# A graph-attention and mixture-of-experts kernel: Wh from a second, column-wise load of x instead of from a normalised and turned copy

## The chip, the cores and the metric

The kernel runs on one core of a Trainium2 chip. The metric is the device time of one execution in microseconds (us). Before the change three runs gave 1003.52, 1007.54 and 1007.66 us, a median of 1007.54 us.

## The reference, cut to what matters

x is 128 graphs of 64 nodes with 256 features, so 8192 rows of 256; adj is 128 x 64 x 64.

```python
h = layernorm(x)                       # (x - mean) / sqrt(var + 1e-5), over the 256 features
Wh = h @ W                             # W: 256 x 256
e = leaky_relu(e_i[:, :, None] + e_j[:, None, :])      # e_i = Wh @ a1, e_j = Wh @ a2
attention = softmax(where(adj == 0, -1e9, e), axis=2)
x = x + elu(attention @ Wh)
xf = layernorm(x)                      # the second norm
logits = xf @ gate_w.T                 # 8 experts, the best two of each row, softmax of the two
routed = sum over the two of weight * w2[e] @ silu(w1[e] @ xf)
shared = (silu(xf @ sg_gate.T) * (xf @ sg_up.T)) @ sg_down.T
out = x + routed + shared
```

## The kernel before

The program has two parts, one after the other. **part_a** does the attention, the second norm, the choice of experts, the shared network, and writes the rows of xn2 to their expert's region in DRAM. **part_b** reads those regions in tiles of 256 rows and does the experts' network. The change is in part_a alone.

part_a works on 16 groups (NG) of 512 rows, that is of 4 tiles (GT) of 128. It is a pipeline written out by hand: each engine runs `body(i, slot)` for i from -3 to 18, and in round i each stage works on another group. U = i+3 is the first norm and its transposition, X = i+2 is Wh, Y = i+1 is the scores and the softmax, V = i is the attention, the elu and the second norm's statistics, Q = i-1 is xn2, its transposition and the logits, F = i-2 (Z on VectorE) is the gate and up products and the choice of experts, R = i-3 is the down product. Rounds 4 to 11 are a loop of two passes over four rounds, the others are written out. Every engine works its own list strictly in order, and semaphores tie the lists together, so a wait holds back everything behind it on that engine.

The first norm of group U takes this way: SyncE loads x_sb (L291); VectorE takes the statistics (`stats1_of`, L718 to L730), after the placing of rows (`place`) and ahead of `softmax_out`; GpSimd makes rstd and shift = -mean*rstd from them (`layer_norm`, L354 to L368: four small instructions); ScalarE writes xn = x*rstd + shift in four instructions (`normed`, L412); TensorE turns xn in two sets of four transposes through the PSUM bank ps_T (`turn`, L555), one set between the third and fourth pair of gate and up products, one after the last pair, at the end of the round; ScalarE copies each set to xnT (L443). One round later TensorE makes the four tiles of Wh, two 128x128 by 128x258 products each, into the one bank ps_W (`wh_tile`, L541), and ScalarE copies each out (`keep_wh`, L428) before the next may start. w_ext is W with two columns more, W @ a1 and W @ a2 (`extend_weights`, L684). ps_T also serves the transposes of xn2.

The order of TensorE in a round is: the score product (L600), attend 0 (L550), down 0 (L588), attend 1, Wh tile 0, down 1, the prefixes of the experts' counts (L530 to L534), Wh tile 1, turn of xn2 half 0, gate and up 0 (L563), turn of xn2 half 1, gate and up 1, turn of the attention weights (L635), Wh tile 2, the logits (L645), gate and up 2, Wh tile 3, turn of xn half 0, gate and up 3, turn of xn half 1. attend 1 writes the bank that attend 0 wrote, and so waits for VectorE's first `relu` (L797), which adds x to relu(z); it reads x from x_again, a second load of the same rows. In each round VectorE begins with the scores: the mask from adj (L836), the sum (L838), leaky relu (L845) and so on, with steps of the choice of experts between them, and then the first relu. It ends the round with `diag` (L700), `hidden` 3 (L827) and `hid_low` 3 (L831) of the shared network. GpSimd's round is the first norm's numbers, the row numbers (L386), five scatters (L374), the second norm's numbers, three scatters, and the cast xT_h of the transposed xn2 (L401). VectorE needs that cast for xT_l (`split_x`, L820), and gate and up 0 needs both.

Of the kernel before, what the change touches and what calls it, by code (L numbers as in the profile page):

```python
# [25 lines left out]
P = 128  # L26
# [41 lines left out]
def gat_moe(nc, x, adj, W, a, gate_wT, experts, shared, out):  # L68
# [44 lines left out]
def part_a(nc, top, sem, v):  # L113
    x, adj, W, a, gate_wT = v["x"], v["adj"], v["W"], v["a"], v["gate_wT"]
# [11 lines left out]
    with ExitStack() as ctx:  # L126
# [30 lines left out]
        x_sb = sb("x_sb", [P, 2, GT, D])  # L157
        x_again = sb("x_again", [P, 2, GT, D])
# [9 lines left out]
        shift1 = sb("shift1", [P, 2, GT])  # L168
        shift2 = sb("shift2", [P, 2, GT])
        prod1 = sb("prod1", [P, GT])  # L170
        prod2 = sb("prod2", [P, GT])
        xn = sb("xn", [P, GT, D])
        xnT = sb("xnT", [P, KD, TG])
# [53 lines left out]
        ps_T = psum("ps_T", [P, TG])  # L227
        ps_W = psum("ps_W", [P, 512])
# [10 lines left out]
        names = ("a_const a_const2 a_wload a_wext mv1_ready ln1_ready xn_ready xnT_ready xnT_copied wh_ready "  # L239
# [8 lines left out]
        for n in "a_xin a_again a_adjin scattered".split():  # L248
            S[n] = [sem(n + "_even"), sem(n + "_odd")]
# [23 lines left out]
        def _(sp):  # L273
            sp.dma_start(x_sb[:, 0], one(x_g, 0)).then_inc(S["a_xin"][0], 32)
            sp.dma_start(w_ext[:, :, 0:D], W.rearrange("(k p) f -> p k f", p=P)).then_inc(S["a_wload"], 16)
            sp.dma_start(a_rows[:], a.rearrange("(o s f) u -> o s (f u)", o=1, s=2).to_broadcast([P, 2, D])).then_inc(S["a_wload"], 16)
            sp.dma_start(x_sb[:, 1], one(x_g, 1)).then_inc(S["a_xin"][1], 32)
            sp.dma_start(gw[:], gate_wT).then_inc(S["a_wload"], 16)
            sp.dma_start(s_raw.rearrange("p m c -> p (m c)"), shared).then_inc(s_loaded, 16)
            for g in range(2):  # L280
                sp.dma_start(adj_sb[:, g], one(adj_g, g)).then_inc(S["a_adjin"][g], 32)
                sp.dma_start(x_again[:, g], one(x_g, g)).then_inc(S["a_again"][g], 32)

            sp.dma_start(w_first[:], experts[:, 0, WC:2 * WC]).then_inc(w_first_loaded, 16)

            def body(i, slot):
                par = slot % 2
                if inside(i + 4, NG) and inside(i + 2, NG):

                    sp.wait_ge(S["xn_ready"], i + 3)  # L290
                    sp.dma_start(x_sb[:, par], one(x_g, i + 4)).then_inc(S["a_xin"][par], 32)  # L291
# [29 lines left out]
        def _(pool):  # L321
# [8 lines left out]
            ch.step(pool.memset(ones_b[:], 1.0))  # L330
# [995 lines left out]
```

## Time and profile before

| | |
|---|---|
| three runs | 1003.52, 1007.54, 1007.66 us |
| the profiled execution | 996.17 us, its span 994.5 us |
| busy share: TensorE, weight loads, VectorE, ScalarE, GpSimd | 90, 83, 67, 55, 48% |
| granted TensorE clock, mean | 0.97 of full |
| part_a | from 0 to about 540 us of the span |
| part_b | from about 540 us on |
| moved by DMA | 96.4 MB, 97 GB/s |

The profile is one execution, 11.4 us shorter than the median of the runs. Matmuls are pipelined: the duration of a record is longer than the distance to the next one, so what a matmul costs TensorE is read from the distance between starts. A float32 matmul leaves two records here, a transpose one. The label xn in the trace stands for both xn and xn2, because numbers in names are left out.

### The profile page before, as it was taken

The page shows a single profiled execution, that of the slowest core. Times are in us where ns is not written, and L with a number is a line of the kernel's source. Part 1 is how long each engine was busy: PE and PEld are TensorE (multiplying, and loading weights), DVE is VectorE, ACT ScalarE, POOL GpSimd, SP SyncE. Part 2 cuts the span into 40 slices and gives each one's busy share as a digit, 9 for nine tenths or more (in the row PEclk, how much of TensorE's full clock was granted, in tenths as well). Part 3 has the DMA queues.
Part 4 walks back from the last instruction along what each step waited for, and adds up shares of the span by engine and source line. Part 5 has one row for each costly group of instructions (what it writes and reads, how often), then busy time and mean ns, then how long its engine had stood idle before and what let it go on. Part 6 is the DMA issues. An engine that isn't in the chain of part 4 may idle for free. (4 is left out here: it accounts for less than half of the span.)

```text
span 994.5 us, 21584 instructions
## 1 busy us (share of the span) xinstructions
PE 895.9 (90%) x6348; PEld 821.1 (83%) x6349; DVE 663.6 (67%) x1471; ACT 542.2 (55%) x926; POOL 473.4 (48%) x472
## 2 busy tenths in 40 slices
PE   3588999999898998999885999999999999999994
PEld 2457778787787877878774999999999999999993
DVE  2747877667766677777564896666666666666661
ACT  3455555655455646545431666666666666666660
POOL 3223334553245543434452897555555555555553
PEclk9868999999999999999997999999999999999997
DMA  6212542233232322211136547555555555555543
GB/s 222 74 61 85 187 160 92 88 112 98 65 113 70 107 75 81 88 58 68 66 116 174 177 76 111 96 87 86 88 86 94 93 86 90 86 86 86 88 66 40
DMA packets 85480, 96.41 MB, mean 97 GB/s; under 512 B 15280, under 2 KB 79024, under 8 KB 85296
## 3 DMA queue, kind: packets, MB, share of 16 engines
q1 hardware_dynamic: 58832, 59.74, 20.4%
q0 software_dynamic: 26592, 36.00, 20.2%
q8 instruction: 27, 0.44, 0.2%
q14 instruction: 29, 0.24, 0.1%
HBM read 48.63 MB, written 47.07 MB: 96 GB/s over the span
## 5 line engine op out<-in xcount | busy, mean ns | idle before, releaser
L1127 POOL DMA_INDIRECT out_rows<-y_sb,rows x142 | 225.3, 1587 | 188.0 <-DVE y_sb L1230 135.1
L374 POOL DMA_INDIRECT regions<-xn,scatter_row x128 | 130.9, 1022 | 96.8 <-DVEq L45 51.5
L1161 ACT ACTIVATE hid<-ps_H 128x512 f32<-128x512 f32 x142 | 84.9, 598 | 162.8 <-PE ps_H L1258 160.1
L1280 PE MATMUL ps_Y<-w_hi,hT_hi 128*128 x568 | 164.8, 290 | 1.8 <-DVE y_sb L1230 1.8
L1198 DVE TENSOR_TENSOR hT_lo<-hid,hT_hi 128x512 fp32r<-128x512 f32 x142 | 108.7, 766 | 83.0 <-ACT hT_hi L1168 82.8
L1258 PE MATMUL ps_H<-xT_hi,up_hi 128*128 128x256 f32 x568 | 159.7, 281 | 2.9 <-DVE xT_lo L1215 2.9
L1258 PE MATMUL ps_H<-xT_hi,up_lo 128*128 128x256 f32 x568 | 159.2, 280 | 0.0
L1280 PE MATMUL ps_Y<-w_hi,hT_lo 128*128 x568 | 158.9, 280 | 0.0
L1258 PE MATMUL ps_H<-xT_lo,up_hi 128*128 128x256 f32 x568 | 158.9, 280 | 0.0
L1280 PE MATMUL ps_Y<-w_lo,hT_hi 128*128 x568 | 158.9, 280 | 0.0
L1258 PEld LDWEIGHTS ps_H<-xT_hi,up_hi 128*128 128x128 f32 x568 | 107.6, 189 | 3.6 <-DVE xT_lo L1215 3.5
L1280 PEld LDWEIGHTS ps_Y<-w_hi,hT_hi 128*128 128x128 f32 x568 | 107.3, 189 | 2.7 <-issue 2.7
L1258 PEld LDWEIGHTS ps_H<-xT_hi,up_lo 128*128 128x128 f32 x568 | 107.7, 190 | 0.0
L1258 PEld LDWEIGHTS ps_H<-xT_lo,up_hi 128*128 128x128 f32 x568 | 107.7, 190 | 0.0
L1280 PEld LDWEIGHTS ps_Y<-w_hi,hT_lo 128*128 128x128 f32 x568 | 107.4, 189 | 0.0
L1280 PEld LDWEIGHTS ps_Y<-w_lo,hT_hi 128*128 128x128 f32 x568 | 107.2, 189 | 0.0
L1204 DVE TENSOR_TENSOR up_lo<-up_raw,up_hi 128x1024 fp32r<-128x1024 f32 x71 | 92.0, 1296 | 22.5 <-ACT up_hi L1154 22.5
L361 POOL TENSOR_SCALAR var_eps<-mv 128x4 f32<-128x4 f32 x32 | 7.1, 223 | 197.3 <-DVE mv L729 193.8
L588 PE MATMUL ps_D<-s_hi,hidT_h 128*128 128x256 f32 x256 | 79.7, 311 | 11.9 <-DVE hidT_l L831 9.3
L1168 ACT CAST hT_hi<-hid 128x512 fp32r<-128x512 f32 x142 | 89.0, 627 | 2.3
L827 DVE TENSOR_TENSOR hidT<-ps_U,gate 128x512 f32<-128x512 f32 x64 | 44.2, 690 | 69.1 <-PE ps_U L563 53.7
L1154 ACT CAST up_hi<-up_raw 128x1024 fp32r x71 | 75.2, 1059 | 12.6 <-issue 12.5
(172 smaller groups left out, 2115.4 us busy)
## 6 DMA issues: line engine op xcount, KB each, us to landing
rows<-regions SPq DMA_DIRECT2D x71, 265.0 KB
x_sb<-in_x SPq DMA_DIRECT2D x16, 512.0 KB
x_again<-in_x SPq DMA_DIRECT2D x16, 512.0 KB
out_rows<-x SPq DMA_DIRECT2D x16, 512.0 KB
up_raw<-in_experts SPq DMA_DIRECT2D x8, 512.0 KB, 7.6
w_lo<-in_experts SPq DMA_DIRECT2D x7, 512.0 KB, 7.1
regions<-zero_rows SPq DMA_DIRECT2D x9, 265.0 KB, 6.2
out_rows<-y_sb,rows POOLq DMA_INDIRECT x142, 3.9
```

The costliest lines, as they stand in the source:

```text
L361: ch.step(pool.tensor_scalar(var_eps[:], mv[:, par, :, 1], EPS, None, ALU.add))
L374: pool.indirect_dma_start(out=regions, out_offset=bass.IndirectOffsetOnAxis(ap=scatter_row[:, par, c:c + 1], axis=0), in_=xn2[:, slot, c % ...
L588: last = pe.matmul(ps_D[:, t], lhs[:, k, col], rhs[:, 2, k * D:(k + 1) * D], start=(n == 0), stop=(n == 3 * KH - 1))
L827: dve.tensor_tensor(hidT[:, b % 2], ps_U[:], gate[:, b % 2], ALU.mult).then_inc(S["hid_ready"], 1)
L1127: pool.indirect_dma_start(out=out, out_offset=bass.IndirectOffsetOnAxis(ap=rows[:, slot, t, D + E:DX].bitcast(U32), axis=0), in_=y_sb[:, s ...
L1154: act.copy(up_hi[:, par], up_raw[:, bass.ds(base, WC)]).then_inc(S["uphi_ready"], 1)
L1161: act.activation(hid[:, ks], ps_H[:, ks], ACT.Silu).then_inc(S["silu_ready"], 1)
L1168: act.copy(hT_hi[:, par, ks], hid[:, ks]).then_inc(S["hhi_ready"], 1)
L1198: dve.tensor_tensor(hT_lo[:, par, ks], hid[:, ks], hT_hi[:, par, ks].bitcast(F32), ALU.subtract).then_inc(S["hlo_ready"], 1)
L1204: dve.tensor_tensor(up_lo[:, par], up_raw[:, bass.ds(base, WC)], up_hi[:, par].bitcast(F32), ALU.subtract).then_inc(S["uplo_ready"], 1)
L1258: last = pe.matmul(ps_H[:, b], lhs[:, par, col], rhs[:, par, k], start=(n == 0), stop=(n == 3 * KD - 1))
L1280: last = pe.matmul(ps_Y[:, t, 0:D], lhs[:, 1 - par, k, t * P:(t + 1) * P], rhs[:, bass.ds(base + k * D, D)], start=(n == 0), stop=(n == 3 ...
```

## The change

A second array with the columns of x on the partitions is made ahead of the launch and given to the kernel (in_x_cols). TensorE multiplies it as it is, without norm. That works because h @ W = rstd * (x - mean) @ W, and (x - mean) @ W = x @ (W - the mean of each column of W), the mean being over the 256 rows of W. So W is centred once at the start (colsum by a matmul with ones, two VectorE instructions), and rstd is applied when ScalarE copies Wh out of PSUM. xn, xnT, shift1, both turns of xn and their copies go. x itself is loaded once into four buffers, for the statistics and for relu, where it was loaded twice. The banks ps_T and ps_W become ps_R[0] and ps_R[1]; Wh tiles 0 and 2 and half 0 of xn2 use the first, tiles 1 and 3 and half 1 the second. On TensorE Wh tile 0 goes ahead of attend 1, on ScalarE its copy ahead of the second elu exponential, and on VectorE stats1_of goes behind hidden 0. SyncE's first loads are put in another order.

```diff
-        ps_T = psum("ps_T", [P, TG])
-        ps_W = psum("ps_W", [P, 512])
+        ps_R = [psum(f"ps_R{n}", [P, 512]) for n in range(2)]
...
-            sp.dma_start(x_sb[:, 0], one(x_g, 0)).then_inc(S["a_xin"][0], 32)
-            sp.dma_start(w_ext[:, :, 0:D], W.rearrange("(k p) f -> p k f", p=P)).then_inc(S["a_wload"], 16)
+            sp.dma_start(w_ext[:, :, 0:D], W.rearrange("(k p) f -> p k f", p=P)).then_inc(S["a_win"], 16)
+            sp.dma_start(x_sb[:, 0], one(x_g, 0)).then_inc(S["a_xin"][0], 64)
+            sp.dma_start(xT_sb[:, 0], x_cols[:, 0]).then_inc(S["a_xTin"][0], 32)
             sp.dma_start(a_rows[:], a.rearrange("(o s f) u -> o s (f u)", o=1, s=2).to_broadcast([P, 2, D])).then_inc(S["a_wload"], 16)
...
                 if inside(i + 3, NG) and inside(i + 1, NG):
+
+                    sp.wait_ge(S["wh_ready"], (i + 2) * GT)
+                    sp.dma_start(xT_sb[:, 1 - par], one(x_cols, i + 3)).then_inc(S["a_xTin"][1 - par], 32)
 
                     sp.wait_ge(S["centred_ready"], i + 2)
                     sp.dma_start(adj_sb[:, 1 - par], one(adj_g, i + 3)).then_inc(S["a_adjin"][1 - par], 32)
-                if inside(i + 2, NG) and inside(i, NG):
+                if inside(i + 4, NG) and inside(i, NG):
 
                     sp.wait_ge(S["relu_ready"], (i + 1) * 2)
-                    sp.dma_start(x_again[:, par], one(x_g, i + 2)).then_inc(S["a_again"][par], 32)
+                    sp.dma_start(x_sb[:, slot], one(x_g, i + 4)).then_inc(S["a_xin"][slot], 64)
...
+            def spread_of_x(g, par):
+
+                pool.wait_ge(S["mv1_ready"], g + 1)
+                wait_if(pool, S["wh_copied"], (g - 1) * GT)
+                wait_if(pool, S["ln1_ready"], g)
+                hold(pool, S["pool_held"])
+                pool.tensor_scalar(var_eps1[:], mv1[:, par, :, 1], EPS, None, ALU.add).then_inc(S["c_ln1"], 1)
+                pool.wait_ge(S["c_ln1"], g + 1)
+                hold(pool, S["pool_held"])
+                pool.tensor_tensor(rstd1[:, par], var_eps1[:], half[:], ALU.pow).then_inc(S["ln1_ready"], 1)
...
                 if t == 0:
-
+                    act.wait_ge(S["ln1_ready"], X + 1)
+
+                    wait_if(act, S["z_ready"], (X - 2) * 2 + 1)
+                elif t == 2:
                     wait_if(act, S["z_ready"], (X - 1) * 2)
-                act.copy(wh[:, par, t], ps_W[:, 0:WX]).then_inc(S["wh_copied"], 1)
+                act.activation(wh[:, par, t], ps_R[t % 2][:, 0:WX], ACT.Identity, scale=rstd1[:, par, t:t + 1]).then_inc(S["wh_copied"], 1)
...
-                if hasU:
-
-                    wait_if(act, S["xnT_ready"], U * 2)
-                    normed(U, x_sb[:, 1 - par], xn, 1 - par, rstd1, shift1, "ln1_ready", "xn_ready")
...
+            def wh_tile(X, par, t, hasQ):
+                if t == 0:
+                    pe.wait_ge(S["a_xTin"][par], through(X, par, 16))
+
+                if t < 2:
+                    wait_if(pe, S["wh_copied"], X * GT + (t - 1))
+                elif hasQ:
+                    pe.wait_ge(S["xn2T_copied"], (X - 3) * 2 + (t - 1))
+                else:
+                    pe.wait_ge(S["wh_copied"], X * GT + (t - 1))
                 for k in range(KD):
-                    last = pe.matmul(ps_W[:, 0:WX], xnT[:, k, t * P:(t + 1) * P], w_ext[:, k],
+                    last = pe.matmul(ps_R[t % 2][:, 0:WX], xT_sb[:, par, k, t * P:(t + 1) * P], w_ext[:, k],
                                      start=(k == 0), stop=(k == KD - 1))
...
+            def turn(Q, src, k, hasX):
+
+                if hasX:
+                    pe.wait_ge(S["wh_copied"], (Q + 3) * GT + (k + 1))
+                elif Q + 3 == NG:
+                    pe.wait_ge(S["wh_copied"], NG * GT)
+                else:
+                    pe.wait_ge(S["xn2T_copied"], Q * 2 + (k - 1))
...
+                if isinstance(i, int) and i == -2:
+                    pe.wait_ge(S["a_win"], 16)
+                    for k in range(KD):
+                        last = pe.matmul(ps_G[:, 0:D], ones_f[:], w_ext[:, k, 0:D], start=(k == 0), stop=(k == KD - 1))
+                    last.then_inc(S["colsum_ready"], 1)
+                    pe.wait_ge(S["a_wext"], 1)
...
+                if hasX:
+                    wh_tile(X, par, 0, hasQ)
                 if hasV:
                     attend(V, par, 1)
...
-                if hasU:
-                    pe.wait_ge(S["xn_ready"], U + 1)
...
-                    turn(xn, 0, "xnT_ready")
                 if hasF:
                     gate_and_up(F, par, 3)
-                if hasU:
-                    pe.wait_ge(S["xnT_copied"], U * 2 + 1)
-                    turn(xn, 1, "xnT_ready")
...
+                dve.wait_ge(S["colsum_ready"], 1)
+                for k in range(KD):
+                    ch.step(dve.scalar_tensor_tensor(out=w_ext[:, k, 0:D], in0=ps_G[:, 0:D], scalar=-1.0 / D, in1=w_ext[:, k, 0:D],
+                                                     op0=ALU.mult, op1=ALU.add))
...
-                if hasU:
-                    stats1_of(U, 1 - par)
                 if hasY:
                     softmax_out(Y)
...
+                if hasU:
+                    stats1_of(U, 1 - par, (slot + 3) % 4)
                 if hasV:
                     stats2_of(V, par, slot)
...
+        "in_x_cols": x.reshape(B * N // 512, 512, KD, P_).transpose(3, 0, 2, 1),
```

## Rows read from the trace of the kernel before

**Rows 1.** Busy time of each engine by stretch: PE, PEld, DVE, ACT, POOL, clock, DMA.

```profile
150.00:200.00 50.00, 45.86 (x279) 39.88 (x278) 34.37 (x92) 29.10 (x56) 24.12 (x31) 1.00 0.28 90
700.00:800.00 100.00, 100.00 (x862) 100.00 (x862) 65.53 (x99) 62.99 (x102) 52.04 (x34) 1.00 0.52 87
```

**Rows 2.** Waits, 130 to 460 us: total, times, longest.

```profile
PE ps_Z L550 <- DVE relu_x L797: 18.2, 11, 3.1
```

**Rows 3.** Timeline, one steady round: start, length, engine, line, [idle before <- releaser].

```profile
319.19 1.13 PE L550 MATMUL ps_Z<-wh,probsT 128*128 128x256 f32 x4 [1.61 <-DVE relu_x L797]
320.16 1.03 PE L541 MATMUL ps_W<-w_ext,xnT 128*128 128x258 f32 x4
...
325.42 0.48 PE L563 MATMUL ps_G<-xT_h,s_hi 128*128 128x512 f32 x1
...
330.50 0.69 DVE L827 TENSOR_TENSOR hidT<-ps_U,gate 128x512 f32<-128x512 f32 x1
...
340.87 0.51 POOL L368 TENSOR_SCALAR shift<-prod 128x4 f32<-128x4 f32 x1 [0.20 <-POOL prod L365]
...
342.69 0.60 PE L555 MATMUL ps_T<-ident,xn 128*128 128x128 f32 x4
...
343.12 0.60 PE L600 MATMUL ps_P<-ej_diag,same_graph 128*128 128x256 f32 x2
...
344.46 0.69 DVE L831 TENSOR_TENSOR hidT_l<-hidT,hidT_h 128x512 fp32r<-128x512 f32 x1 [0.82 <-ACT hidT_h L455]
345.07 1.32 DVE L836 TENSOR_SCALAR mask<-adj_sb 128x256 f32<-128x256 int32 x1
345.18 1.05 POOL L401 CAST xT_h<-xn2T 128x1024 fp32r<-128x1024 f32 x1
...
349.06 1.13 PE L550 MATMUL ps_Z<-wh,probsT 128*128 128x256 f32 x4 [1.61 <-DVE relu_x L797]
```

**Rows 4.** A group by line, 130 to 460 us: busy, mean ns of one.

```profile
L724 DVE BATCH_NORM_STATS2 stats<-x_sb 128x6 f32<-128x256 f32 x36 | 12.7, 414 | 2.4 <-DVE scatter_row L788 2.4
```

**Rows 5.** Timeline, round 13, the first without a group U.

```profile
408.59 1.13 PE L550 MATMUL ps_Z<-wh,probsT 128*128 128x256 f32 x4 [1.60 <-DVE relu_x L797]
...
430.93 0.70 PE L600 MATMUL ps_P<-ej_diag,same_graph 128*128 128x256 f32 x2 [0.37 <-DVE ej_diag L700]
...
432.77 0.29 DVE L836 TENSOR_SCALAR mask<-adj_sb 128x256 f32<-128x256 int32 x1
...
435.73 1.13 PE L550 MATMUL ps_Z<-wh,probsT 128*128 128x256 f32 x4 [0.37 <-DVE relu_x L797]
```

**Rows 6.** Timeline, round 3: VectorE beside GpSimd's cast, and attend 1.

```profile
102.47 1.93 DVE L831 TENSOR_TENSOR hidT_l<-hidT,hidT_h 128x512 fp32r<-128x512 f32 x1 [0.83 <-ACT hidT_h L455]
102.79 1.05 POOL L401 CAST xT_h<-xn2T 128x1024 fp32r<-128x1024 f32 x1
...
107.28 0.91 PE L550 MATMUL ps_Z<-wh,probsT 128*128 128x256 f32 x3 [0.77 <-DVE relu_x L797]
```

**Rows 7.** Timeline, the start: rounds -2 to 1, the end of the reductions first.

```profile
12.07 0.06 DVE L692 MEMSET leaky<- 128x1 f32 x1
...
16.20 2.06 PE L541 MATMUL ps_W<-w_ext,xnT 128*128 128x258 f32 x4 [0.77 <-ACT xnT L443]
...
26.48 0.60 PE L600 MATMUL ps_P<-ej_diag,same_graph 128*128 128x256 f32 x2
...
48.75 1.11 PE L635 MATMUL ps_P<-ident,block_probs 128*128 128x128 f32 x4 [2.97 <-DVE block_probs L714]
...
54.02 1.12 PE L555 MATMUL ps_T<-ident,xn 128*128 128x128 f32 x4
...
56.72 1.06 PE L600 MATMUL ps_P<-ej_diag,same_graph 128*128 128x256 f32 x2
```

**Rows 8.** Timeline at 258 us, round 8.

```profile
258.13 1.13 PE L550 MATMUL ps_Z<-wh,probsT 128*128 128x256 f32 x4 [3.14 <-DVE relu_x L797]
```

**Rows 9.** Busy time by engine in the stretch behind it.

```profile
260.00:262.00 2.00, 2.00 (x10) 1.81 (x9) 2.00 (x6) 0.92 (x3) 0.00 (x0) 0.50 0.29 66
```

More of the change, by code:

```diff
@@ L65, in wait_if, with gat_moe @@
         eng.wait_ge(sem, value)
-def gat_moe(nc, x, adj, W, a, gate_wT, experts, shared, out):
+def gat_moe(nc, x, x_cols, adj, W, a, gate_wT, experts, shared, out):
     T, D = x.shape
@@ L113, in part_a @@
 def part_a(nc, top, sem, v):
-    x, adj, W, a, gate_wT = v["x"], v["adj"], v["W"], v["a"], v["gate_wT"]
+    x, x_cols, adj, W, a, gate_wT = (v[k] for k in ("x", "x_cols", "adj", "W", "a", "gate_wT"))
     T, D, N, E, KD, GT, TG, NG = (v[k] for k in ("T", "D", "N", "E", "KD", "GT", "TG", "NG"))
@@ L237, in part_a @@
         E_TOT = E_TOT[:, 0:E]
-        names = ("a_const a_const2 a_wload a_wext mv1_ready ln1_ready xn_ready xnT_ready xnT_copied wh_ready "
+        names = ("a_const a_win a_wload a_wext colsum_ready mv1_ready ln1_ready wh_ready "
                  "wh_copied diag_ready score_ready score_read centred_ready exp_ready probs_ready probsT_ready "
@@ L247, in part_a @@
         S = {n: sem(n) for n in names.split()}
-        for n in "a_xin a_again a_adjin scattered".split():
+        S["a_xin"] = [sem(f"a_xin_{n}") for n in range(4)]
+        for n in "a_xTin a_adjin scattered".split():
             S[n] = [sem(n + "_even"), sem(n + "_odd")]
@@ L435, in keep_xn2T @@
                     wait_if(act, S["xlo_ready"], Q)
-                act.copy(xn2T[:, k], ps_T[:]).then_inc(S["xn2T_copied"], 1)
-            def keep_xnT(U, par, k):
-                act.wait_ge(S["xnT_ready"], U * 2 + (k + 1))
-                if k == 0:
-                    wait_if(act, S["wh_ready"], U * GT)
-                act.copy(xnT[:, k], ps_T[:]).then_inc(S["xnT_copied"], 1)
+                act.copy(xn2T[:, k], ps_R[k][:]).then_inc(S["xn2T_copied"], 1)
             def silu(F, b):
@@ L606, in body @@
                     down(R, 0)
+                if hasX:
+                    wh_tile(X, par, 0, hasQ)
                 if hasV:
                     attend(V, par, 1)
[L609 to L613 removed]
                 if hasR:
@@ L627, in body @@
                 if hasQ:
-                    pe.wait_ge(S["xn2T_copied"], Q * 2 + 1)
-                    turn(xn2[:, (slot + 3) % 4], 1, "xn2T_ready")
+                    turn(Q, xn2[:, (slot + 3) % 4], 1, hasX)
                 if hasF:
@@ L790, in place, with relu @@
                     hold(dve, S["rows_ready"])
-            def relu(V, par, h):
-                if h == 0:
-                    dve.wait_ge(S["a_again"][par], through(V, par, 16))
+            def relu(V, slot, h):
                 ts = slice(2 * h, 2 * h + 2)
@@ L947, in body @@
                 if hasV:
-                    relu(V, par, 0)
+                    relu(V, slot, 0)
                 if hasY:
@@ L961, in body @@
                 if hasV:
-                    relu(V, par, 1)
+                    relu(V, slot, 1)
                 if hasZ:
```

76 lines of the change are left out of this document (28 added, 48 removed).

## The prediction, made before the changed kernel was run

> **What bounds the kernel now.** I read the busy time by stretches first. In part_b [rows 1] TensorE is busy for the whole stretch at the full clock. The change doesn't touch part_b, so I count nothing there. In part_a's middle TensorE is busy for 45.9 of 50 us [rows 1], the next engine, VectorE, for 34.4. So TensorE is near its limit, but about a tenth is waiting, and the question is what fixes a round. The waits answer it [rows 2]: nearly all of TensorE's idle time there is one wait, attend 1 for VectorE's first relu, 18.2 us in 11 rounds, 1.65 each. The timeline of one round [rows 3] shows the loop. Attend 1 starts at 319.19 and again at 349.06, so a round is 29.87 us. TensorE works from attend 1 to the end of gate and up 3 at 342.69 (the turn behind it starts there), which is 23.50 us. Then VectorE has the way: hidden 3, hid_low 3 at 344.46, mask at 345.07, score steps, relu, and attend 1 at 349.06, which is 6.37 us. While VectorE does this TensorE does the turn, the score product, attend 0 and down 0, and then stands idle for 1.61 us. A round is therefore TensorE's 23.50 plus VectorE's 6.37, and a cut on either side counts in full until TensorE's own work fills the round.
>
> **A round that is almost the new one.** Round 13 has no group U any more: no turns of xn, no xn on ScalarE, no statistics of x. Its attend 1 is at 408.59, the next at 435.73 [rows 5], so it takes 27.14 us against 29.87, with 0.74 us of idle time left in it. The new round does nearly the same work, plus the statistics of x on VectorE.
>
> **The parts, round by round (rounds 3 to 12).**
>
> The two turns of xn go. Their records are 0.60 us for four, but four transposes take TensorE only from 342.69 to 343.12, 0.43 us [rows 3]. Two turns are 0.86 us of TensorE, of which the half that lies between attend 1 and the end of gate and up 3 shortens the loop.
>
> Wh tile 0 goes ahead of attend 1. Four like records, attend's, take from 319.19 to 320.16, 0.97 us, with the start after a wait in them [rows 3]; for the tile I take 0.7, with 0.97 as the upper end. It leaves the loop and fills idle time.
>
> The statistics of x (4 x 0.414 us [rows 4], with their ends about 1.9 us) go behind hidden 0. Hidden 0 starts at 330.50, 11.3 us after attend 1 [rows 3], and gate and up 1 waits for it 0.5 us. It comes up to 1.9 us earlier, so this wait goes. Placed behind it, the statistics stand ahead of hidden 1 and cost up to 1.9 us there; hidden 2 is not due for another 3 us, so VectorE has caught up by then.
>
> ScalarE loses the four instructions for xn and two copies. The last copy stood between hidden 3 and the high half of it, worth about 0.1 us of the way. The copies of Wh get a scale. I bound each between 0 and 0.2 us more than now; they are off the loop, since each has a tile or a turn of cover through the second bank. Without that cover it would be 0.5 us at a tile.
>
> These make TensorE's part 23.50 - 0.43 - 0.7 - 0.5 = 21.9 us. On VectorE's part one thing can change more than all of them: **the mask**. It takes 1.32 us in this round and 0.29 in round 13 [rows 3, 5]. In the first case GpSimd's cast runs at 345.18, beside it, and in the second it was over. In round 3 the cast began 0.3 us after hid_low, and there hid_low takes 1.93 us for 0.69 [rows 6]. So one of the two engines is held until the other is done, and it is chance who meets the cast. Where will it be? GpSimd's list hangs on the statistics of x. They end about 1.8 us later after attend 1, while prod and shift (about 0.6 us) go. So the cast, 25.99 us after attend 1 now, comes at about 27.2, while attend 1 comes again sooner. The mask starts 2.4 us after gate and up 3 has ended [rows 3], less 0.1, so at about 21.9 + 2.3 = 24.2, clear of the cast. VectorE's part is then 6.37 - 1.03 - 0.1 = 5.2 us, and the loop 21.9 + 5.2 = 27.1 us. The other limit is TensorE without a wait: round 13 less its 0.74 us of idle time, 26.4 us. The cast now falls just behind the relu, on two-input work of VectorE, which may cost up to 1.05 us on the way to xT_l, for which gate and up 0 waits. Now xT_l is ready just about when gate and up 0 would start. The ends for this are 0 and 1.05 us; I take little, since the cast will meet the tail of an instruction and not all of one. A round of 27.2 us is my value, with 26.4 and 28.2 as ends. From 107.28 [rows 6] to 408.59 are ten rounds, so the sum is 10 x (29.87 - 27.2) = 27 us, with 17 and 35 as ends.
>
> The Trainium skill says of this pair (SBUF — State Buffer, Who interferes with whom) that VectorE and GpSimd share a port pair under an exclusive lock: whichever starts first holds it to its end. It names two kinds of VectorE instruction that meet GpSimd, the fast modes and those with two inputs in SBUF. The 1.32 and 1.93 us agree with it. By the rule a moved cast is not gone, it finds another victim; that is the first rival below.
>
> **The start (rounds -3 to 2).** Wh tile 0 of group 0 starts at 16.20 us, behind the norm, two turns and two copies. After the change it waits for W, its column sums, the centring and the four reductions with a. Those reductions end at 12.07 us now [rows 7], because they waited for a_rows and gw; the centring is two instructions of about 0.43 us, done before a_rows is there. So the tiles start at about 12 us. They no longer alternate with their copies, and no turns stand ahead of the first score product, now at 26.48 us: I expect it at 19 to 20, 7 us sooner. Bounds are 2 us (if the loads in their new order are late: W, x and xT are 1.3 MB ahead of a_rows) and 8. In round 0 TensorE waits 2.97 us for block_probs [rows 7], of which the moved statistics are 1.9, and from 54.02 to 56.72 it turns xn at half clock, 2.7 us: 4.6 in all. Round 1 has the same at 3 to 4 us, round -1 some 1.5, round 2 some 2.7. That is 19 us in sum. I take 16, since gaps here halve the clock and shift; ends 8 and 22.
>
> **Rounds 13 on** keep everything but 0.4 us. x is loaded four groups ahead, a whole round before its statistics, and the columns of x are asked for a round before their first use, as many bytes as the second load of x had. SyncE waits first for wh_ready, which is up by then, and behind that wait stands adj, whose own wait comes later. I count 0, with 0 to 3 us against it if the 4 MB of experts' weights ahead of it in round 3 delay it; a lead of over 20 us covers that.
>
> Sum: 27 + 16 + 0.4 = 43 us. From the profiled 996.2 us this gives 953. The runs' median stands 11.4 us above the profiled run, so the forecast is 1007.5 - 43 = 964 us. Ends: 1007.5 - 25 = 982 and 1007.5 - 57 = 950.
>
> **Rivals.**
>
> *The lock finds a new victim* (0.17). The cast or the later pow of GpSimd meets VectorE's work in every round for 1.05 us, on the way to relu or to xT_l. For it: rows 3 and 6 show two victims at two phases. Against it: in round 13 the way was clear for the mask. A round of 28.2 us gives 17, the start 14, so 976 us.
>
> *Only the turns' own time* (0.08). A wait for a bank takes the place of what the loop gave back, so that TensorE saves 0.86 us a round and no more: 9 us, and 8 at the start, so 990 us. Each of the turns of xn2 and of tiles 2 and 3 waits now for a copy that ScalarE makes in order. Against it: each copy is asked for 2 us or more ahead.
>
> *GpSimd is late, and the kernel slower* (0.03). The second norm's shift is ready at 341.38 [rows 3], 22.2 us after attend 1; it moves to 23.4, and ScalarE needs it at about 24.9 for xn2. Behind xn2 in ScalarE's list stand the copy of Wh tile 0 and the second exponential, and so TensorE's turn and VectorE's second relu. Beyond the 1.5 us of slack each us late is a us of a round. A gap of 3.14 us in TensorE was followed by the half clock [rows 8, 9] and a round of 31 us, so at about 4 us late a round would be 27.2 + 2.5 + 1.8 = 31.5 and ten of them 16 us slower, which with the start's 16 gives 1007; at 4.5 us and more the sum is 1013.
>
> The Trainium skill describes the same switching of TensorE's clock between full and half with its activity (TensorE: Matmul & The Clock Gate, Part 1: The HAM clock gate). Rows 9 show 0.50 behind the gap and agree.
>
> *All waits go* (0.09): 26.4 us a round, and the start without the half clock: 35 + 22, so 950 us.
>
> **Chances and range.** The forecast 964 has 0.63. The range from 949 to 983 takes in the first and the last rival and leaves out the other two. Half a percent, 5 us, is about what a measurement here can tell from no change. Faster by more: 0.94; within: 0.03; slower: 0.03.
>
> **What would show it.** Attend 1 to attend 1 in the middle: 27.2 us; 28 or more would show the lock or a bank. The mask at 0.29 us, not 1.32. The wait of attend 1 for relu at under 0.5 us. TensorE's waits for the copies of Wh and xn2T: none above 0.3 us in the middle. The first score product at 19 to 20 us. The cast 27 us after attend 1, and who is long beside it. The forecast is wrong if the round is above 28.3 us, if the start gives less than 8, or if the loads of xT make TensorE wait.

## The result, and the profile after

Four runs of the changed kernel gave a median of 962.96 us (961.24 to 969.31), beside 1005.53 us for the kernel before on the same chip: a ratio of 0.9597 [0.9533, 0.9662], with its 95% interval in the brackets. The forecast was 964. Its profiled execution took 961.29 us, with a span of 959.6.

Where the time went is read from four points of the two timelines: attend 1 of round 3, attend 1 of round 13, the first transposition of part_b, and the end. The third column is a second profiled execution of the unchanged kernel, taken later.

| stretch, us | before | before, second profile | after |
|---|---|---|---|
| start to attend 1 of round 3 | 107.28 | 112.21 | 91.12 |
| ten rounds, to attend 1 of round 13 | 301.31 | 301.30 | 281.77 |
| to part_b | 133.71 | 136.53 | 133.96 |
| part_b | 452.2 | 455.0 | 452.7 |
| span | 994.5 | 1005.0 | 959.6 |

The ten rounds give 19.5 us against either profile of before. The start gives 16.2 us against the first profile and 21.1 against the second. After the change it varies too: the profiles of e4, e6, e8 and e1 below, which differ little from the kernel after in the start, have attend 1 of round 3 at 92.15, 93.75, 94.10 and 95.10 us, so the start's gain is 12 to 21 us. The two last stretches are as they were.

The busy time by stretches of the kernel after (columns as in [rows 1]) shows the same two pictures as before: part_b full, and part_a's middle with TensorE at 48.0 of 50 us instead of 45.9 (46.8 in the second profile of before).

```profile
60.00:100.00 40.00, 35.37 (x198) 29.64 (x199) 31.66 (x95) 20.84 (x39) 15.65 (x20) 0.96 0.30 97
150.00:200.00 50.00, 48.02 (x282) 40.86 (x281) 37.26 (x111) 25.26 (x44) 22.95 (x29) 1.00 0.34 105
700.00:800.00 100.00, 100.00 (x863) 100.00 (x861) 65.85 (x100) 61.52 (x99) 51.23 (x33) 1.00 0.50 87
```

The waits of the kernel after, 100 to 430 us (engine, line, waited for: total, times, longest):

```profile
PE ps_E L528 <- DVE chosen L766: 6.2, 9, 0.7
...
PE ps_Z L555 <- DVE relu_x L802: 4.4, 2, 3.7
```

The 18.2 us of waiting for relu in 11 rounds of [rows 2] are down to 4.4, of which 3.7 is one gap in round 8. In their place is a wait that before did not stand out: the prefixes of the experts' counts wait for VectorE's `chosen` (the marks of the two experts that each row takes), 0.7 us in nearly every round. The timeline of one steady round shows how it comes about (columns as in [rows 3]):

```profile
174.21 1.13 PE L555 MATMUL ps_Z<-wh,probsT 128*128 128x256 f32 x4
...
179.29 0.19 PE L528 MATMUL ps_E<-chosen,before 128*128 128x32 bf16 x1 [0.70 <-DVE chosen L766]
...
184.49 0.50 PE L575 MATMUL ps_G<-xT_h,s_hi 128*128 128x512 f32 x1 [0.25 <-ACT gate L454]
184.62 0.69 DVE L832 TENSOR_TENSOR hidT<-ps_U,gate 128x512 f32<-128x512 f32 x1 [0.33 <-ACT gate L454]
...
187.50 0.23 POOL L375 TENSOR_SCALAR var_eps<-mv 128x4 f32<-128x4 f32 x1 [11.22 <-DVE mv L736]
...
196.90 0.59 PE L618 MATMUL ps_P<-ej_diag,same_graph 128*128 128x256 f32 x2
...
199.14 0.29 DVE L841 TENSOR_SCALAR mask<-adj_sb 128x256 f32<-128x256 int32 x1
...
201.36 0.68 DVE L802 SCALAR_TENSOR_TENSOR relu_x<-ps_Z,x_sb 128x512 f32<-128x512 f32 x1
...
202.10 1.13 PE L555 MATMUL ps_Z<-wh,probsT 128*128 128x256 f32 x4
202.10 0.73 PEld L555 LDWEIGHTS ps_Z<-wh,probsT 128*128 128x128 f32 x4 [0.29 <-DVE relu_x L802]
...
203.13 1.04 POOL L411 CAST xT_h<-xn2T 128x1024 fp32r<-128x1024 f32 x1
203.22 1.25 DVE L858 TENSOR_TENSOR masked<-masked,row_max 128x256 f32<-128x256 f32 x1
...
206.95 0.17 DVE L766 TENSOR_SCALAR chosen<-rank 128x32 bf16<-128x32 f32 x1
...
207.17 0.19 PE L528 MATMUL ps_E<-chosen,before 128*128 128x32 bf16 x1 [0.68 <-DVE chosen L766]
```

The round is 202.10 - 174.21 = 27.89 us (29.87 in [rows 3]). The mask is short, 0.29 us, and attend 1's products show no wait; its weight load shows 0.29 us for relu. But GpSimd's cast now meets `masked<-masked,row_max`: 1.25 us, where the same instruction takes 0.42 us alone. VectorE has no gap between the relu at 201.36 and `chosen` at 206.95, so the 0.83 us pass through its whole list to TensorE's prefixes, which wait 0.68.

The start (columns as before):

```profile
13.85 0.42 DVE L696 CUSTOM_DVE_ANT_0 leaky<-w_ext,a_rows 128x256 f32<-128x256 f32 x1 [5.07 <-DMA gw<-in_gate_wT]
...
15.87 5.44 PE L546 MATMUL ps_R<-w_ext,xT_sb 128*128 128x258 f32 x16 [8.27 <-DVE leaky L699]
...
22.33 0.70 PE L618 MATMUL ps_P<-ej_diag,same_graph 128*128 128x256 f32 x2 [1.03 <-DVE ej_diag L707]
...
42.55 0.66 PE L647 MATMUL ps_P<-ident,block_probs 128*128 128x128 f32 x4 [2.69 <-DVE block_probs L721]
...
60.69 1.22 PE L618 MATMUL ps_P<-ej_diag,same_graph 128*128 128x256 f32 x2 [1.02 <-DVE ej_diag L707]
```

The first Wh tile starts at 15.87 us, 0.33 us ahead of [rows 7], because VectorE waits 5.07 us for the small array gw before its reductions. The first score product is 4.15 us ahead (22.33 against 26.48).

### The profile page after: what moved, and what is told of

The parts are those of the page before. It is cut to its first block and busy times, and to the rows that moved or that the text cites. A ratio compares the mean times of both kernels' runs of the same rounds, so it can differ in the third digit from the quotient of the medians.

```text
span 959.6 us, 21141 instructions
## 1 busy us (share of the span) xinstructions
PE 877.1 (91%) x6224; PEld 807.8 (84%) x6225; DVE 660.1 (69%) x1473; ACT 501.1 (52%) x830; POOL 470.6 (49%) x441
## 5 line engine op out<-in xcount | busy, mean ns | idle before, releaser
L375 POOL TENSOR_SCALAR var_eps<-mv 128x4 f32<-128x4 f32 x16 | 3.8, 239 | 173.1 <-DVE mv L736 164.0
L1159 ACT CAST up_hi<-up_raw 128x1024 fp32r x71 | 75.2, 1059 | 13.8 <-issue 13.6
```

The lines of the kernel that those rows point to most:

```text
L1159: act.copy(up_hi[:, par], up_raw[:, bass.ds(base, WC)]).then_inc(S["uphi_ready"], 1)
```

## The experiments

The theory going in: the 0.7 us by which a round misses the forecast are the cast's new victim; the rivals put them elsewhere (the tile's move, a bank, GpSimd, the turns). Each kernel was compared with the kernel before on its own chip.

### The cast moved, in the kernel after and in the kernel before

**e1_cast_early**: the kernel after, with the cast right behind GpSimd's first scatter instead of at the end of its list.

```diff
-            BEFORE_NORM = 5
+            BEFORE_NORM = 4
...
-                    scatter((slot + 2) % 4, par, range(BEFORE_NORM))
...
+                    scatter((slot + 2) % 4, par, range(1))
                 if inside(i - 1, NG):
                     pool.wait_ge(S["xn2T_copied"], i * 2)
...
                     pool.tensor_copy(xT_h[:, 1 - par], xn2T[:]).then_inc(S["xhi_ready"], 1)
+                if inside(i - 2, NG):
+                    scatter((slot + 2) % 4, par, range(1, BEFORE_NORM))
```

> The kernel after, with GpSimd's cast xT_h moved from behind all eight scatters to behind the first, and four scatters instead of five ahead of the second norm's numbers. There VectorE has a gap of 1.9 us. Theory (the cast holds the port that VectorE's masked - row_max needs, 1.25 us for 0.42, and this delays chosen, for which TensorE's prefixes wait 0.7 us in each round): the instruction falls back to 0.42 us, the wait for chosen goes, the round falls from 27.85 to 27.1 us, the whole by 7 to 9 us. Rival (TensorE's own work is the bound and the wait for chosen only moves to the next wait, gate and up 1 for silu): the round stays within 0.2 us and the whole within 2 us.

Ratio 0.9487 [0.9405, 0.9569], span 954.5 us. Its timeline shows two rounds of the cast, and the instructions that matter:

```profile
191.58 0.69 DVE L838 TENSOR_TENSOR hidT_l<-hidT,hidT_h 128x512 fp32r<-128x512 f32 x1 [0.69 <-ACT hidT_h L463]
192.35 1.05 POOL L406 CAST xT_h<-xn2T 128x1024 fp32r<-128x1024 f32 x1
...
197.57 0.59 PE L620 MATMUL ps_P<-ej_diag,same_graph 128*128 128x256 f32 x2
...
199.81 0.28 DVE L843 TENSOR_SCALAR mask<-adj_sb 128x256 f32<-128x256 int32 x1
...
203.89 0.41 DVE L860 TENSOR_TENSOR masked<-masked,row_max 128x256 f32<-128x256 f32 x1
...
206.79 0.17 DVE L768 TENSOR_SCALAR chosen<-rank 128x32 bf16<-128x32 f32 x1
...
207.02 0.19 PE L530 MATMUL ps_E<-chosen,before 128*128 128x32 bf16 x1
...
212.23 0.50 PE L577 MATMUL ps_G<-xT_h,s_hi 128*128 128x512 f32 x1 [0.23 <-ACT gate L456]
...
218.65 2.38 DVE L838 TENSOR_TENSOR hidT_l<-hidT,hidT_h 128x512 fp32r<-128x512 f32 x1 [0.69 <-ACT hidT_h L463]
...
219.42 1.05 POOL L406 CAST xT_h<-xn2T 128x1024 fp32r<-128x1024 f32 x1
```

The victim takes 0.41 us, the prefixes start without a wait, and gate and up 1 starts at 158.15, 185.16 and 212.23: 27.03 us a round, 0.8 less. The ten rounds are 8.5 us shorter and the two behind them 2.0; the ratios differ by 11 us. So the meeting with `masked<-masked,row_max` is the cause of the wait for `chosen`, and of all by which a round missed. But the cast has not stopped meeting VectorE. In the round of 192.35 it meets nothing; in the nine other rounds of the middle it meets `hid_low` 1, which takes 2.38 us for 0.69 (at 218.65). VectorE's gap of 1.92 us behind it shrinks to 0.21, and nothing else is late: the meeting now stands in front of a gap, and so costs the round nothing.

**e2_before_cast_early**: the same in the kernel before, with two scatters ahead of the cast.

```diff
-                    scatter((slot + 2) % 4, par, range(BEFORE_NORM))
...
+                    scatter((slot + 2) % 4, par, range(2))
...
                     pool.tensor_copy(xT_h[:, 1 - par], xn2T[:]).then_inc(S["xhi_ready"], 1)
+                if inside(i - 2, NG):
+                    scatter((slot + 2) % 4, par, range(2, BEFORE_NORM))
```

> The kernel before, with the same cast moved to behind the second scatter, where VectorE waits 3 us for the up product, and four scatters ahead of the second norm. Theory (a round is TensorE's part plus VectorE's part, and the mask costs the latter 1.03 us): mask 0.29 us, the wait of attend 1 for relu 0.6 for 1.61 us, the round 28.85 for 29.87 us, the whole 9 to 10 us shorter, with no part of the change made. Rival (the wait for relu is not what fixes the round): less than 3 us.

Ratio 0.9837 [0.9771, 0.9904]. The cast is at 186.09, and

```profile
196.32 0.29 DVE L838 TENSOR_SCALAR mask<-adj_sb 128x256 f32<-128x256 int32 x1
...
199.28 1.13 PE L552 MATMUL ps_Z<-wh,probsT 128*128 128x256 f32 x4 [0.57 <-DVE relu_x L799]
```

the mask takes 0.29 us, attend 1 waits 0.57 instead of 1.61, and the round (199.28 to 228.11) is 28.83 us. The 1.03 us of the mask are worth 1.04 us a round, as the prediction counted them. Here too the cast meets `hid_low` 1 instead (at 186.18, 1.52 us for 0.69), in front of a gap. The ratio says that 1.6 of the 4 per cent of the whole change could be had by this one move, without the change; its interval leaves 1.0 to 2.3, and the rounds from 3 on account for about 10 us, 1.0 per cent.

### The statistics put back

**e3_stats_back**: the kernel after, with `stats1_of` ahead of `softmax_out` again. **e10_early_stats** is the same on top of e1_cast_early, where the meeting with the cast costs nothing.

```diff
+                if hasU:
+                    stats1_of(U, 1 - par, (slot + 3) % 4)
                 if hasY:
                     softmax_out(Y)
...
-                if hasU:
-                    stats1_of(U, 1 - par, (slot + 3) % 4)
                 if hasV:
                     stats2_of(V, par, slot)
```

> The kernel after, with the statistics of x back ahead of softmax_out on VectorE. Theory: hidden 0 comes 1.6 to 1.9 us later, up product 1 waits for it about 1 us in each of ten rounds, and in rounds -1 to 2 block_probs comes 1.9 us later for a TensorE that already waits for it: 1 x 10 + 3 x 1.5, so 12 to 16 us longer, the round at 28.8 us. Rival (VectorE has slack there): below 4 us, all of it in the first rounds.

> The kernel of e1 with the statistics of x back ahead of softmax_out, as in e3. In e3 the round was 29.54 us and the mask 1.53. Theory (two causes lie in e3: the later hidden 0, and the mask that met the cast again because the round's phase moved): without the lock the mask is 0.29 and the round 28.3 us or less, so 1.0 to 1.3 us of e3's 1.7 us are left for the statistics' place. Rival (the statistics' place does it all): the round stays at 29 us and more.

e3 gave 0.9796 [0.9730, 0.9862], 20 us behind the kernel after, more than the 12 to 16 expected. Its round is 29.54 us, and two things have come back, of which the expectation had only the first (timeline of e3_stats_back):

```profile
171.41 0.50 PE L575 MATMUL ps_U<-xT_h,s_hi 128*128 128x512 f32 x1 [1.00 <-DVE hidT L832]
...
184.69 1.53 DVE L841 TENSOR_SCALAR mask<-adj_sb 128x256 f32<-128x256 int32 x1
...
185.01 1.06 POOL L411 CAST xT_h<-xn2T 128x1024 fp32r<-128x1024 f32 x1
...
188.89 1.13 PE L555 MATMUL ps_Z<-wh,probsT 128*128 128x256 f32 x4 [1.15 <-DVE relu_x L802]
```

TensorE waits for hidden 0, and the cast meets the mask again. e10 gave 0.9716 [0.9662, 0.9770], with rounds of 28.40 us (194.32 to 222.70 is 28.38), 1.35 above e1, and here the mask takes 0.41 us while the up product of gate and up 1 waits for hidden 0:

```profile
194.32 0.50 PE L577 MATMUL ps_G<-xT_h,s_hi 128*128 128x512 f32 x1 [0.25 <-ACT gate L456]
196.89 0.50 PE L577 MATMUL ps_U<-xT_h,s_hi 128*128 128x512 f32 x1 [0.90 <-DVE hidT L834]
```

The theory of e10 held but for the mask, 0.12 us longer than in e1, for which no cause is shown. So the place of the statistics is worth 1.35 us a round by itself, these 0.12 us in it. The other 29.54 - 28.40 = 1.1 us of e3 are the cast on the mask, instead of a meeting that costs nothing. That the statistics' place decides where the cast falls is the coupling: GpSimd's list begins with a wait for them.

### Tile 0 put back

**e4_tile0_back**: the kernel after, with Wh tile 0 and its copy behind attend 1 again. **e11_early_tile0**: the same on top of e1.

```diff
-                if hasX:
-                    wh_tile(X, par, 0, hasQ)
                 if hasV:
                     attend(V, par, 1)
+                if hasX:
+                    wh_tile(X, par, 0, hasQ)
```

> The kernel after, with Wh tile 0 and its copy back behind attend 1 and the second exponential. Theory (tile 0 fills the time in which attend 1 would wait for relu): attend 1 waits 0.9 us for relu in each round, the tile's 0.9 us stands in the way of down 1 and gate and up 0, the round rises from 27.85 to 28.5 us, the whole by 6 to 9 us. Rival (the wait of the prefixes for chosen takes it up, since VectorE and not TensorE is late there): the round rises by less than 0.2 us, the whole by less than 2 us.

> The kernel of e1 with Wh tile 0 and its copy back behind attend 1, as in e4, where nothing changed. Theory (in e4 the wait for chosen, set by VectorE and the lock, covered the tile; in the kernel of e1 TensorE has no such wait): attend 1 waits about 1 us for relu and the round rises by 0.7 to 0.9 us to 27.8, the whole by 7 to 9 us. Rival (the tile's place is worth nothing in any case): the round within 0.2 us of 27.03.

e4: 0.9596 [0.9538, 0.9654], the round 27.89 us (175.25 to 203.14), no different from the kernel after. The waits have changed places:

```profile
175.25 1.13 PE L555 MATMUL ps_Z<-wh,probsT 128*128 128x256 f32 x4 [0.76 <-DVE relu_x L802]
...
176.37 1.25 DVE L858 TENSOR_TENSOR masked<-masked,row_max 128x256 f32<-128x256 f32 x1
...
180.33 0.19 PE L528 MATMUL ps_E<-chosen,before 128*128 128x32 bf16 x1 [0.21 <-DVE chosen L766]
```

0.76 at attend 1 and 0.21 at the prefixes, where the kernel after has 0 and 0.68: with the meeting on VectorE's list, VectorE sets when TensorE goes on, and the tile only fills one hole or the other. e11, where the meeting costs nothing: 0.9545 [0.9493, 0.9598] and 27.46 us (148.06 to 175.52), 0.43 above e1, with attend 1 waiting 0.77. So the move is worth nothing in the kernel after and 0.4 us once the meeting is out of the way. My theory of e4 missed, and the rival held; the 0.7 to 0.9 us expected of e11 were about twice too much.

### The turns put back

**e5_turns_added**: the kernel after with four idle transposes at each of the two old places. **e9_early_turns**: on top of e1.

```diff
                 if hasX:
                     wh_tile(X, par, 3, hasQ)
+                if inside(i + 3, NG):
+                    for t in range(GT):
+                        pe.transpose(ps_E[:, 256:256 + P], ident[:], ident[:])
                 if hasF:
                     gate_and_up(F, par, 3)
+                if inside(i + 3, NG):
+                    for t in range(GT):
+                        pe.transpose(ps_E[:, 256:256 + P], ident[:], ident[:])
```

> The kernel after with the two sets of four transposes put back on TensorE alone, in their old places (ahead of gate and up 3, and behind it) and in all rounds that had them; they turn the identity into spare columns of a PSUM bank, nobody reads them and nobody waits for them. Theory (a round is VectorE's way from the end of gate and up 3 to chosen, plus TensorE's way from there to gate and up 3): the set ahead of gate and up 3 costs its 0.35 to 0.43 us in each round, the set behind it costs nothing, since TensorE would wait there: the round 28.2 for 27.85 us, the whole 4 to 6 us longer. Rival (TensorE is the bound through and through): both sets count, 0.8 us a round, 10 to 12 us in all.

> The kernel of e1 (the cast early, no lock in VectorE's way) with the two sets of four transposes of e5 put back on TensorE alone. Theory (in e5 the round rose by 1.06 us because the cast met another instruction, ge times lower_e, 1.84 us for 0.41; with the cast out of the way only the transposes' own time is left): the round rises from 27.03 us by 0.8 to 0.9, both sets in full, since TensorE is the bound of that kernel, or by 0.4 if the one behind gate and up 3 lies in a wait: 27.4 to 27.9 us. Rival (the transposes cost their recorded 0.27 us each): 29.2 us.

e5: 0.9743 [0.9715, 0.9771], the round 28.91 us (165.15 to 194.06), 1.0 more, where 28.2 us had been expected. That is above the turns' own 0.86, and its timeline says why:

```profile
183.37 1.84 DVE L764 TENSOR_TENSOR ge<-ge,lower_e 128x256 f32<-128x256 f32 x1
...
183.87 1.05 POOL L411 CAST xT_h<-xn2T 128x1024 fp32r<-128x1024 f32 x1
...
185.86 0.38 PE L600 MATMUL ps_D<-s_hi,hidT_h 128*128 128x256 f32 x1 [1.39 <-DVE x L824]
```

The longer round has put the cast on another victim, `ge` at 1.84 us for 0.41, and down 1 waits 1.39 us behind it. e9, where the meeting costs nothing: 0.9575 [0.9522, 0.9627] and 27.46 us (156.99 to 184.45), 0.43 above e1. Only the set ahead of gate and up 3 counts. The set behind it takes TensorE 0.44 us, from 169.79 to the score product at 170.23 (timeline of e9_early_turns), and the prefixes still start 9.46 us after the end of gate and up 3:

```profile
169.79 0.60 PE L673 MATMUL ps_E<-ident 128*128 128x128 f32 x4
...
179.25 0.19 PE L530 MATMUL ps_E<-chosen,before 128*128 128x32 bf16 x1
```

In e1 the same way takes 207.02 - 197.57 = 9.45 us without these transposes. So TensorE has 0.43 us to spare on that way in e1, though its products show no wait there; the weight loads of e1 show waits there, 0.29 us for relu at attend 1 and 0.53 for VectorE's x at down 1. It is still VectorE's list, up to `chosen`, that sets this part of the round, and the prediction was right to count only one half of the turns' time.

### One bank again

**e7_one_bank**: the kernel after, with all four tiles of Wh and half 0 of xn2 in one bank.

```diff
-                    last = pe.matmul(ps_R[t % 2][:, 0:WX], xT_sb[:, par, k, t * P:(t + 1) * P], w_ext[:, k],
+                    last = pe.matmul(ps_R[0][:, 0:WX], xT_sb[:, par, k, t * P:(t + 1) * P], w_ext[:, k],
...
-                    pe.wait_ge(S["wh_copied"], (Q + 3) * GT + (k + 1))
+                    pe.wait_ge(S["wh_copied"], (Q + 3) * GT + 2)
```

> The kernel after with all four Wh tiles and half 0 of xn2 in one PSUM bank, so that each tile waits for the copy of the one before; half 1 keeps the other bank. Theory (in a middle round each copy is long done when the next tile comes, only the first rounds run tile behind tile): the round stays at 27.85 us, the whole 2 to 5 us longer, all of it before 70 us. Rival (the second bank is what took the waits out of the middle): 0.5 us a round and more, 7 us or more in all.

0.9771 [0.9737, 0.9805], the round 28.67 us (164.48 to 193.15), 0.8 more:

```profile
164.48 0.19 PE L528 MATMUL ps_E<-chosen,before 128*128 128x32 bf16 x1 [0.69 <-DVE chosen L763]
...
166.38 0.65 PE L564 MATMUL ps_R<-ident,xn 128*128 128x128 f32 x4 [0.57 <-ACT wh L441]
```

The cast meets the same victim as in the kernel after, and on top of it the turn waits 0.57 us for ScalarE's copy of tile 1. The second bank is worth 0.8 us a round. The theory, no change in the middle, missed, and the rival held. The prediction named 0.5 for a tile without that cover.

### The start, and the best version

**e6_a_first**: the kernel after, with a_rows and gw loaded right behind W. **e8_both**: e1 and e6 together.

```diff
             sp.dma_start(w_ext[:, :, 0:D], W.rearrange("(k p) f -> p k f", p=P)).then_inc(S["a_win"], 16)
+            sp.dma_start(a_rows[:], a.rearrange("(o s f) u -> o s (f u)", o=1, s=2).to_broadcast([P, 2, D])).then_inc(S["a_wload"], 16)
+            sp.dma_start(gw[:], gate_wT).then_inc(S["a_wload"], 16)
             sp.dma_start(x_sb[:, 0], one(x_g, 0)).then_inc(S["a_xin"][0], 64)
```

> The kernel after with the loads of a_rows and gw (the two that the reductions with a wait for by one semaphore) moved up to stand right behind W on SyncE. Theory (the first Wh tile waits at the start for gw, the tenth load in the new order): the reductions begin at 9 instead of 13.9 us, the first Wh tile stands at 11 to 12 instead of 15.9 us, the whole 3 to 5 us shorter. Rival (x, xT or another chain is due at the same time): less than 1 us.

> The kernel after with both the early cast (as in e1) and the early loads of a_rows and gw (as in e6). Theory: the two act in different stretches and add up, 10 + 4 us, so about 949 us beside a kernel after at 963. Rival: the gain of the start is lost again in rounds 0 to 2, where VectorE is behind, and about 953 us come out as with the early cast alone.

```profile
13.28 6.51 PE L546 MATMUL ps_R<-w_ext,xT_sb 128*128 128x258 f32 x16 [5.67 <-DVE leaky L699]
20.82 0.70 PE L618 MATMUL ps_P<-ej_diag,same_graph 128*128 128x256 f32 x2 [1.03 <-DVE ej_diag L707]
...
61.52 0.79 PE L618 MATMUL ps_P<-ej_diag,same_graph 128*128 128x256 f32 x1 [1.03 <-DVE ej_diag L707]
```

In e6 the first tile starts 2.59 us earlier and the first score product 1.51, but by round 1 the score product stands at 61.52 us against 60.69: nothing is left, and the 3 to 5 us expected did not come. The ratio is 0.9610 [0.9565, 0.9655]. The two rounds between wait for VectorE (block_probs, ej_diag), not for the first tile. e8 gave 0.9484 [0.9458, 0.9511], median 951.04 us: the fastest kernel measured, and no different from e1 alone; the rival of e8 held. The cast's move is what it adds to the change: on the same chip e6, which lacks only that move, took 964.20 us, and the intervals of the two ratios lie apart.

### The kernel before once more

**b_again**: the kernel before, unchanged.

> The kernel before once more, unchanged, for a second profile of it: the first one was 11 us shorter than the median of the runs. Theory (the rounds of the middle are the same in every execution, the start is not, where gaps halve TensorE's clock): rounds of 29.87 us again, and a first attend 1 of round 3 that stands up to 10 us later than at 107.28. Rival: the difference lies in part_b.

0.9999 [0.9968, 1.0031] over ten runs, span 1005.0 us. The table at the top shows where its 10.5 us over the first profile lie: 4.9 ahead of round 3, 0.0 in the ten rounds, 2.8 up to part_b and 2.8 in it. So the theory holds for the middle, and the difference lies in the start and, as the rival had it, behind it as well. In the busy time by stretches, 60 to 100 us has the granted clock at 0.79 of full in this execution and at 0.86 in the first profile; the kernel after has 0.96 there.

```profile
60.00:100.00 40.00, 32.36 (x145) 25.53 (x145) 26.16 (x85) 21.57 (x43) 9.80 (x18) 0.79 0.18 55
```

So a round of the middle is firm to 0.1 us between executions, and the start is not: what the change gives there is 12 to 21 us.

## Why the prediction was right, and where it missed

**The total and the sign: right.** 964 forecast, 962.96 measured. That it came so near is partly luck, for its parts are not as near: the ten rounds gave 19.5 us where 27 were counted, and the start 12 to 21, by which executions one takes, where 16 were. From profile to profile the sum is 34.9 us against the first and 45.4 against the second, with 43 forecast and 42.6 between the medians.

**VectorE's part of the loop: right.** 5.2 us were forecast from the end of gate and up 3 to attend 1. It is 202.10 - 196.90 = 5.20. The mask is at 0.29 and the wait for relu gone but for the 0.29 us in attend 1's weight load, and e2 prices the mask at 1.04 us a round against the 1.03 taken. What was not seen is that VectorE's way does not end at relu. Its list runs on from `hid_low` 3 past relu to `chosen` without a gap, and the prefixes start 207.17 - 196.90 = 10.27 us after the end of gate and up 3 (9.45 in e1, where the meeting costs nothing). That way sets the round.

**TensorE's part: missed by 0.8 us.** 21.9 were forecast and 196.90 - 174.21 = 22.69 measured. The step that failed is "The ends for this are 0 and 1.05 us; I take little, since the cast will meet the tail of an instruction and not all of one". The meeting costs 0.83 us, and each round pays it in full: TensorE's products show 0.68 to 0.70 of it as a wait, and e1 gets 0.8 back. With it out of the way both parts are as forecast: in e1 TensorE's is 197.57 - 175.70 = 21.87 us and VectorE's 202.77 - 197.57 = 5.20. Even the path was wrong: I looked at xT_l and gate and up 0, and it was `chosen` and the prefixes that came late. The rival of the new victim, at 0.17, had the mechanism; its price of 28.2 us a round was too high, 27.89 stood between the two.

Two lesser sizes went with it. The cast was forecast at 27.2 us after attend 1 and stands at 203.13 - 174.21 = 28.92. GpSimd's first instruction of the round moved from 329.25 - 319.19 = 10.06 to 187.50 - 174.21 = 13.29 us, 3.2 us later where I took 1.8, since the statistics now stand behind hidden 0, which waits in its turn for silu. The wait of gate and up 1 for hidden 0 did go, as forecast. The kernel before has two waits there, and the 0.25 us left in the kernel after are the other one, for ScalarE's gate:

```profile
329.10 0.50 PE L563 MATMUL ps_G<-xT_h,s_hi 128*128 128x512 f32 x1 [0.22 <-ACT gate L448]
...
331.24 0.50 PE L563 MATMUL ps_U<-xT_h,s_hi 128*128 128x512 f32 x1 [0.49 <-DVE hidT L827]
```

**The parts' prices.** The sum gave 0.43 to the turns (e9: 0.43), 0.7 to tile 0 (e4: 0, e11: 0.4), 0.5 to the statistics (e10: 1.35), nothing to the second bank with 0.5 if it were missing (e7: 0.8). Each was read as if it were alone. What undoing a part costs depends on who is next: tile 0 is worthless as long as the prefixes wait for `chosen` anyway, and the statistics are worth more than the wait that they held, because hidden 0 slips with them from no wait at all to 0.9 us.

**The floor: not reached, and about right as a size.** "All waits go" had 26.4 us. The best round is 27.03. The waits that its products show, 0.23 us, would leave 26.8 for TensorE's own work, but e9 fits its second set of transposes, 0.43 us, in without making the round longer, so the work is about 27.03 - 0.23 - 0.43 = 26.4 us. The waits that products show are not all of TensorE's waiting; some stand only in its weight loads.

**The start: the sum right, its first step wrong.** Forecast: tiles at 12 us, the first score product at 19 to 20. Measured: 15.87 and 22.33. The failed step is that the reductions end at about 12 us; one semaphore covers a_rows and gw, gw is now behind the loads of x, xT and adj, and VectorE waits for both. But e6 shows that this matters little. The gain of the start is made later, in rounds -1 to 2: the lead in score products grows from 4.15 us (22.33) to 13.6 (60.69 against 74.25). The wait for block_probs did not give the 1.9 us that were counted in round 0: it is 2.69 us where it was 2.97 [rows 7], and 1.56 in the next round. What the parts are worth there can be read roughly from the kernels that lack one, each from a single execution. Attend 1 of round 3 stands at 91 to 95 us with the whole change, at 99.94 and 100.37 with the statistics back in their old place (e10, e3) and at 102.53 with one bank (e7), so these two hold most of the gain. The turns are less clear, with 93.33 (e9) and 97.19 (e5), and the tile's place gives nothing, with 92.15 (e4) and 93.57 (e11).

**Part_b and rounds 13 on: right**, 452.7 and 133.96 us against 452.2 and 133.71. No wait for the columns of x appears.

**The lock.** In the steady rounds each VectorE instruction that is held beside the cast (mask, `hid_low`, `masked<-masked,row_max`, `ge<-ge,lower_e`) either reads two SBUF operands or is the mask, which is quicker for its size than they are (0.29 us against 0.42 for 128x256), and each took 1.25 to 2.4 us there. The Trainium skill (SBUF — State Buffer, Who interferes with whom) names two kinds, fast modes and two SBUF inputs, and says that whoever issues first gets the port pair for the whole instruction. The prediction called the 1.32 and 1.93 us in agreement with this. By the records' starts they are not: the mask of [rows 3] starts 0.11 us before the cast and `hid_low` of [rows 6] 0.32 us before it, and both are the ones that are held. So is the mask in e3, 0.32 us ahead, `ge` in e5, 0.50 us ahead, and `hid_low` 1 in e1, 0.77 us ahead. Alone, the two last would have been over before the cast's record begins. Read by the records, then, being first did not protect VectorE's instruction, and the measurement decides; whether the cast is issued, or takes the port, before its record begins, no run here shows.

What the records do give is the price. In the six meetings whose rows stand here VectorE's instruction ends as if it had begun 0.12 to 0.14 us before the cast's end and had then taken its usual time: in e5 183.87 + 1.05 + 0.41 - 0.12 = 185.21, the end of `ge`, and in e1 219.42 + 1.05 + 0.69 - 0.13 = 221.03, the end of `hid_low` 1. So the earlier the victim starts, the more it loses.

## What to carry to other kernels

A GpSimd instruction of 1 us that reads SBUF met some VectorE instruction in nearly every round of these kernels; after a change, find the new victim and follow VectorE's list behind it to the first engine that waits, with the full price of the meeting as the likely value. A meeting costs nothing only where a gap of VectorE follows. It can be worth more to move that instruction ahead of a gap of VectorE's (here 1.1% on top of the change, 1.6% without it) than to remove work. Price a part by undoing it in a kernel where the other limit is away, and take TensorE's own work per round as the floor before adding up gains. The waits of its products alone make that floor too high; idle work that does not lengthen the round, as in e9, shows the rest.

## What the runs showed of the hardware that I had not expected

The same cast of 1.05 us cost VectorE from 0.83 us (1.25 for 0.42, kernel after) over 1.43 (1.84 for 0.41, e5) to 1.69 us (2.38 for 0.69, e1) in a steady round, more than its own length. In one meeting the cast was held as well: in e10 `hid_low` 0 starts at 85.50 us and takes 1.27, and the cast, from 86.11 on, takes 1.55 us for 1.05. Which instruction is hit hangs on tenths of a us in where the cast falls: `masked<-masked,row_max` in the kernel after and in e7, two instructions earlier `ge` in e5, and the mask in e3. In e1 `hid_low` 1 starts 0.77 us before the cast at 191.58 and at 218.65 alike; it goes free the first time and is held the second.

Copying a tile of Wh with a per-partition scale takes ScalarE 0.48 us, where the plain copy before took 0.37. And in round 8, the first of the second pass of the loop, VectorE stands still for 2.50 us in the kernel after, with no releaser that the profile shows:

```profile
229.59 0.29 DVE L841 TENSOR_SCALAR mask<-adj_sb 128x256 f32<-128x256 int32 x1 [2.50 <-issue]
...
233.72 1.49 PE L555 MATMUL ps_Z<-wh,probsT 128*128 128x256 f32 x4 [3.66 <-DVE relu_x L802]
```

Attend 1 then waits 3.66 us, as it waited 3.14 in [rows 8]. This gap stands in the kernels before and after alike and was left as it is; nothing here shows its cause.
